# Attention heads: exponentials subtracted by halves between the maxima, and the second bank's sum moved to GpSimd

**Profiler page.** One profiled execution on the slowest core, in us unless ns is written; L12 is line 12 of the kernel. 1 busy time (PEld: TensorE's weight loads), 2 busy tenths in 40 slices (PEclk: granted clock), 3 DMA queues, 4 the chain that ended last, 5 costly groups with the idle time before them and its releaser, 6 DMA issues.

```text
span 3093.3 us, 35306 instructions
## 1 busy us (share of the span) xinstructions
PE 2862.6 (93%) x11664; PEld 2178.6 (70%) x11664; DVE 2208.7 (71%) x3038; ACT 1702.3 (55%) x2219; POOL 1420.7 (46%) x1119
## 2 busy tenths in 40 slices
PE   5998999989999899998999989999899998999988
PEld 4766786767776677666777668766687666876666
DVE  4777767767677676776767777677676776767765
ACT  2666436664366643765436754466544665446643
POOL 2567116660267602675036651366413664136731
PEclk9999999999999999999999999999999999999999
DMA  8333223322233212332133331343212432134210
GB/s 309 88 85 77 77 68 94 89 68 75 74 105 78 70 69 74 107 90 58 66 89 102 81 85 39 89 111 77 85 46 80 115 72 85 42 84 113 64 52 28
DMA packets 156517, 259.80 MB, mean 84 GB/s; under 512 B 68400, under 2 KB 68528, under 8 KB 152880
## 3 DMA queue, kind: packets, MB, share of 16 engines
q1 hardware_dynamic: 156336, 257.55, 29.5%
HBM read 131.41 MB, written 28.02 MB: 52 GB/s over the span
## 4 chain that ended last, share of the span: by engine, by line
PE 75%; DVE 8%; DMA 7%; issue 4%; ACT 3%; SPq 2%; POOL 1%; DVEq 0%; POOLq 0%; ACTq 0%
PE ps_misc L1423 9%; PE ps_s L1429 6%; PE ps_s L1430 6%; PE ps_acc L1506 6%; PE ps_misc L1371 6%; PE ps_acc L1491 6%; PE ps_misc L1373 6%; PE ps_misc L1372 5%; PE ps_s L1373 3%; PE ps_s L1372 3%; PE ps_s L1371 3%; DMA k_hl<-q_hh 3%; DVE mx_half L1075 2%; DMA x_r<-head_low 2%; PE ps_acc L1664 2%
## 5 line engine op out<-in xcount | busy, mean ns | idle before, releaser
L816 ACT ACTIVATE eh<-ps_s 128x1024 fp32r<-128x1024 f32 (+1 forms) x640 | 602.2, 941 | 676.1 <-PE ps_s L1430 520.2
L1075 DVE TENSOR_REDUCE mx_half<-ps_misc 128x1 f32<-128x512 f32 x992 | 674.3, 683 | 268.7 <-PE ps_misc L1423 262.6
L1121 DVE TENSOR_TENSOR el<-ps_s,eh 128x1024 fp32r<-128x1024 f32 (+1 forms) x640 | 710.6, 1110 | 156.4 <-ACT ps_s L819 127.3
L691 POOL TENSOR_TENSOR e_add<-e_add,eh 128x512 f32<-128x512 f32 x496 | 637.9, 1286 | 59.3 <-ACT eh L816 21.6
L819 ACT ACTIVATE ps_s<-ps_s 128x1024 f32<-128x1024 f32 (+1 forms) x640 | 598.5, 935 | 0.0
L1491 PE MATMUL ps_acc<-eh,v_all 128*128 128x512 f32 x1024 | 394.4, 399 | 9.7 <-ACT ha L862 9.7
L1423 PE MATMUL ps_misc<-k_hl,q_hh 128*128 128x512 f32 x736 | 334.7, 464 | 68.9 <-DVE mx_half L1075 40.9
L1429 PE MATMUL ps_s<-q_hh,k_hl 128*128 128x512 f32 x896 | 362.7, 405 | 15.1 <-DVE el L1121 9.4
L697 POOL TENSOR_TENSOR e_low<-e_add,e_high 128x512 fp32r<-128x512 f32 x128 | 164.8, 1288 | 444.9 <-issue 444.9
L1430 PE MATMUL ps_s<-q_lm,k_h 65*128 65x512 f32 x896 | 359.8, 402 | 0.0
L1423 PEld LDWEIGHTS ps_misc<-k_hl,q_hh 128*128 128x128 f32 x736 | 224.5, 309 | 181.9 <-DVE mx_half L1075 96.2
(11 more groups left out here) (168 smaller groups left out, 5304.7 us busy)
## 6 DMA issues: line engine op xcount, KB each, us to landing
w_qk<-qk_hl SPq DMA_DIRECT2D x70, 512.0 KB, 3.5
w_v<-v_hl SPq DMA_DIRECT2D x22, 1024.0 KB, 6.9
x_in<-in_x SPq DMA_DIRECT2D x8, 2048.0 KB, 7.7
x_mid<-in_x SPq DMA_DIRECT2D x8, 2048.0 KB, 8.3
out<-x_mid SPq DMA_DIRECT2D x16, 1024.0 KB, 4.4
inverse<-rden_row SPq DMA_DIRECT2D x112, 128.0 KB, 2.9
k_hl<-q_hh SPq DMA_DIRECT2D x96, 128.0 KB, 2.2
k_hl<-q_lm SPq DMA_DIRECT2D x96, 128.0 KB, 2.3
```

The source lines that it names most:

```text
L691: added(nc.gpsimd.tensor_tensor(e_add[:], e_add[:], e[:, half(a)].bitcast(F32), ALU.add))
L816: nc.scalar.activation(eh[i % 2][:, 0:width], src, ACT.Exp, scale=scale).then_inc(e_hi, 1)
L1075: drain(nc.vector.reduce_max(mx_half[h % 2][:, t, n : n + 1], misc(pair), AX_X), what)
L1121: nc.vector.tensor_tensor(el[i % 2][:, 0:width], src, eh[i % 2][:, 0:width].bitcast(F32), ALU.subtract).then_inc(emptied, 1)
```

**Timings so far.**

| what | value |
|---|---|
| median of three runs | 3091.93 us (3090.68 to 3096.94) |
| profiled execution, its own time and its span | 3095.12 us, 3093.3 us |
| TensorE busy | 2862.6 us (93%), granted clock 0.991 |
| VectorE busy | 2208.7 us (71%) |
| ScalarE busy | 1702.3 us (55%) |
| GpSimd busy | 1420.7 us (46%) |
| one exponential, rounded (L816), in full (L819) | 941 ns, 935 ns on average |
| subtraction into `el` (L1121) | 1110 ns on average |
| row of maxima (`q_lm<-mx`), from issue to landing | 1.9 us |
| low key transfer (`k_hl<-q_lm`), from issue to landing | 2.3 us |

**Computes.**

```python
xn = group_norm(x, norm_w, norm_b)
qkv = jnp.einsum('bchw,oc->bohw', xn, qkv_w)
q, k, v = jnp.split(qkv.reshape(Bx * NUM_HEADS, 3 * head_dim, N), 3, axis=1)
attn = jnp.einsum('bct,bcs->bts', q * scale, k * scale)
attn = jax.nn.softmax(attn, axis=-1)
h = jnp.einsum('bts,bcs->bct', attn, v)
h = jnp.einsum('bchw,oc->bohw', h.reshape(Bx, Cx, Hx, Wx), proj_w) + proj_b[None, :, None, None]
return h + x
```

**Patch.** VectorE subtracts the exponentials in two halves, one behind each half of the maximum. Bank B is copied by ScalarE into `hb`; DMAs bring both halves of `ha` to the partitions of `hf`, and GpSimd adds all of it once per head. ScalarE runs the full exponential right behind the rounded one, and takes the head's high part one tile later. The sync engine's queue is reordered. The projection has one group of matmuls to a tile, in twelve tiles, not two in six.

```diff
+def unit_of(i):
+    h, j = divmod(i, ST)
+    if h + 2 < HEADS and j < 5:
+        return ("qk", h + 2, 0, KT - 1) if j == 0 else ("qk", h + 2, 1, j - 1)
+    if h + 3 < HEADS:
+        return ("qk", h + 3, 0, j - 5)
+    if 0 <= i - PROJECT_FROM < 2 * len(PROJECT):
+        return (*PROJECT[(i - PROJECT_FROM) // 2], (i - PROJECT_FROM) % 2)
...
+            def move_a(b, h, n):
+                done = b * LAST + h
+                sp.wait_ge(a_taken, b * UNITS + NH * h + n + 1)
+                if n == 0:
+                    if done:
+                        sp.wait_ge(h_added, done)
+                    sp.dma_start(ha_other[0:D, :], ha[D:P, half(0)]).then_inc(moved[0], 16)
+                else:
+                    sp.dma_start(ha_other[D:P, :], ha[0:D, half(1)]).then_inc(moved[1], 16)
+                    sp.wait_ge(moved[0], 16 * (done + 1))
+                    sp.dma_start(ha[D:P, half(0)], ha[D:P, half(1)]).then_inc(moved[2], 16)
...
                 for h in range(HEADS):
+                    if h:
+                        move_a(b, h - 1, 1)
                     if h + 2 < HEADS:
                         move_high(b, h + 2, 0)
                     if h:
                         spread_denominators(b, h - 1, 1)
+                    if h > 1:
+                        place_head(b, h - 2)
                     if h + 2 < HEADS:
                         move_low(b, h + 2, 0)
                     max_row(b, h, 1)
...
-                    if h > 1:
-                        place_head(b, h - 2)
                     if h + 2 < HEADS:
                         twin_q(b, h + 2, 0)
                     if h:
                         return_inverses(b, h - 1)
+                    if h < LAST:
+                        move_a(b, h, 0)
...
-                def add_rest(h, n):
-                    pool.wait_ge(b_added, b * UNITS + NH * h + n + 1)
...
+                def merge_head(h):
+                    c, done = half(h % 2), b * LAST + h
+                    for i in range(3):
+                        pool.wait_ge(moved[i], 16 * (done + 1))
+                    nc.gpsimd.tensor_tensor(hf[:, c], ha[:, half(0)], ha_other[:], ALU.add).then_inc(h_added, 1)
...
+                    nc.gpsimd.tensor_tensor(hf[:, c], hf[:, c], hb[:], ALU.add).then_inc(b_added, 1)
...
                         if i + 1 < HEADS * ST:
                             head_exp_high(b, i + 1)
+                            head_exp_full(i + 1)
...
-                        if i + 1 < HEADS * ST:
-                            head_exp_full(i + 1)
-                        if h > 1 and j == 0:
-                            head_hi(h - 2)
-                        if h and j == 0:
-                            copy_denominators(h - 1, 1)
-                        if j == QT:
-                            copy_denominators(h, 0)
+                        if h and j == 0:
+                            copy_b(h - 1, 1)
+                        if j == QT:
+                            copy_b(h, 0)
+                        if h > 1 and j == 1:
+                            head_hi(h - 2)
...
-                        if h and j == 1:
-                            add_b(h - 1, 1)
-                        if j == QT + 1:
-                            add_b(h, 0)
+                        if h == LAST and j == QT + 1:
+                            add_b()
...
                         if maximum:
                             row_max(b, *maximum, only=0)
...
-                        head_exp_lo(h, j)
+                        head_exp_lo(h, j, 0)
...
+                        if maximum:
+                            row_max(b, *maximum, only=1)
+                        head_exp_lo(h, j, 1)
                         if h and j == 2:
                             invert_denominators(h - 1)
-                        if maximum:
-                            row_max(b, *maximum, only=1)
```

More of the change, by code:

```diff
@@ L63 @@
 PIECES = tuple((n, slice(i * HALF // 2, (i + 1) * HALF // 2)) for n in range(NH) for i in range(2))
[L67 to L71, removed]
+PROJECT_FROM = 5 * ST + 5
+PROJECT = (("proj", 0, 0), ("proj", 1, 0), ("proj", 2, 0), ("proj", 2, 1), ("proj", 3, 0), ("proj", 3, 1))
+LAST_PROJECT = PROJECT[-1]
 TAIL = (
@@ L155, in psum_uses @@
                 add(("s", *divmod(h * ST + j + 1, ST)))
-            for unit in units(h, j):
-                if unit and unit[3] == 0:
-                    add(unit[:3])
+            unit = unit_of(h * ST + j)
+            if unit and unit[3] == 0:
+                add(unit[:3])
     for n in range(NH):
@@ L255, in attention_kernel @@
         w_p_0 = sb("w_p", [P, 2, C], F32R)
-        w_p_2 = sb("w_p2", [P, 2, C], F32R)
         w_qk = [sb(f"w_qk{i}", [P, 2, KT, P], F32R) for i in range(2)]
@@ L266, in attention_kernel @@
         ha = sb("ha", [P, N])
+        ha_other, hb = sb("ha_other", [P, HALF]), sb("hb", [P, HALF])
         head_high = sb("head_high", [P, HALF], F32R)
@@ L308, in attention_kernel @@
         e_added, add_hi, add_lo = sem("e_added"), sem("add_hi"), sem("add_lo")
+        moved = [sem(f"moved{i}") for i in range(3)]
+        wp2_loaded, wp2_read, tail_rest = sem("wp2_loaded"), sem("wp2_read"), sem("tail_rest")
         h_added, h_scaled, h_hi, h_lo, h_in = (sem(n) for n in ("h_added", "h_scaled", "h_hi", "h_lo", "h_in"))
@@ L348, in den_row @@
         def den_row(h):
-            return k_h1_f[h % 2][3 * P // 4 : 3 * P // 4 + 1, :]
+            return k_h1_f[h % 2][3 * P // 4 : 3 * P // 4 + 1, half(1)]
         def tail_columns(i):
@@ L386, in attention_kernel @@
         hl = [hl_0[:], x_r[:, 1, :], x_r[:, 3, :], q_hh[0]]
-        w_p = [w_p_0[:], chunk(3), w_p_2[:], q_lm[0]]
+        w_p = [w_p_0[:], chunk(3), xl[:, KT - 1, :], q_lm[0]]
         w_p = [t if len(t.shape) == 3 else t.rearrange("p (a n) -> p a n", a=2) for t in w_p]
@@ L525, in spread_denominators @@
                 sp.wait_ge(b_taken, b * UNITS + NH * h + n + 1)
-                sp.dma_start(den_c[:, n * QT : (n + 1) * QT], den_row(h)[:, half(n)]).then_inc(den_spread[n], 16)
+                row = den_row(h) if n else hb[D : D + 1, :]
+                sp.dma_start(den_c[:, n * QT : (n + 1) * QT], row).then_inc(den_spread[n], 16)
+            def move_a(b, h, n):
[9 more added lines that the diff above has]
+                    sp.dma_start(ha[D:P, half(0)], ha[D:P, half(1)]).then_inc(moved[2], 16)
             def return_inverses(b, h):
@@ L566, in image @@
                     if h == LAST:
-                        wait_filled(b, ("s", LAST - 1, ST - 1))
-                        load_wp(3)
                         wait_filled(b, LAST_PROJECT)
                         load_wv1(0)
-                    if h > 1:
-                        place_head(b, h - 2)
                     if h + 2 < HEADS:
@@ L576, in image @@
                         return_inverses(b, h - 1)
+                    if h == LAST:
+                        load_wp(3)
+                    if h < LAST:
+                        move_a(b, h, 0)
                     if h + 2 < HEADS:
@@ L580, in image @@
                         load_wqk(h + 4)
+                    if h == 5:
+                        wait_filled(b, ("qk", LAST, 1))
+                        sp.dma_start(w_p[2].bitcast(F32), p_hl[2]).then_inc(wp2_loaded, 16)
                     if h == 5 and next_x is not None:
@@ L637, in _ @@
             sp.wait_ge(w2_out, (2 * KT + 2) * 16)
-            for p in (0, 2):
-                sp.dma_start(w_p[p].bitcast(F32), p_hl[p]).then_inc(wp_kept, 16)
+            sp.dma_start(w_p[0].bitcast(F32), p_hl[0]).then_inc(wp_kept, 16)
             sp.wait_ge(wv_out, 16)
@@ L698, in low_sum, with add_rest @@
                     pool.wait_ge(add_lo, unit + 1)
-                def add_rest(h, n):
-                    pool.wait_ge(b_added, b * UNITS + NH * h + n + 1)
[L703 to L706, removed]
+                def merge_head(h):
[3 more added lines that the diff above has]
+                    nc.gpsimd.tensor_tensor(hf[:, c], ha[:, half(0)], ha_other[:], ALU.add).then_inc(h_added, 1)
+                    pool.wait_ge(h_added, done + 1)
+                    pool.wait_ge(b_taken, b * UNITS + NH * (h + 1))
+                    nc.gpsimd.tensor_tensor(hf[:, c], hf[:, c], hb[:], ALU.add).then_inc(b_added, 1)
+                    pool.wait_ge(b_added, done + 1)
+                def add_rest():
+                    pool.wait_ge(tail_rest, NH * b + 1)
+                    c = half(1)
+                    nc.gpsimd.tensor_tensor(hf[D:P, c], hf[D:P, c], ha[D:P, half(0)], ALU.add).then_inc(tail_rest, 1)
+                    pool.wait_ge(tail_rest, NH * b + 2)
                 def scale_head(h):
                     pool.wait_ge(rden_back, 16 * NH * (b * LAST + h + 1))
-                    pool.wait_ge(h_added, b * UNITS + NH * (h + 1))
                     c = half(h % 2)
@@ L731, in image @@
                     add_tile(h, 1)
+                    add_tile(h, 2)
                     if h:
```

(94 more changed lines are left out.)

**Effect.** The edit cost 6.7% of the run time.

The changed kernel takes 3301.38 us (median; 3295.50 to 3306.14), against 3093.18 us for the kernel before on the same chip: a ratio of 1.0671 (95% interval 1.065 to 1.0692), or 208.2 us more, 26 us for each image.

The account below looks back on a forecast made before the run. TensorE was taken to bound the heads, slowed by VectorE: about 29.6 us a head, 25.5 of it matmuls. Gains against the later row gave likeliest 3 us more an image, about 23 over eight: 3115 us, range 3050 to 3165.

Parts of the forecast that it names:

- The chain to the row: Sync queue before tile 4's scores, from head 2 on: row lands about 9.1 us after tile 2's first exponential starts, scores 2.8 later.
- Heads 2 to 6 come out near even: Heads 2 to 6: the gain between maxima and the later scores of tile 4 about cancel, within 1 us.
- 2 to 3 us less for each head: Row maxima in each head: without VectorE's second-bank add and with half the subtraction behind each maximum, 2 to 3 us less.
- The matmuls' own 25.5 us: TensorE in a head: 112 matmuls at 0.228 us each need some 25.5 of about 29.6 us.
- VectorE's part: VectorE's 0.68 us add ahead of a maximum goes, twice a head; ScalarE's copies and two GpSimd adds fit into idle time.
- The spread projection: Projection matmuls spread over more tiles: worth about 1 us.
- The first and the last heads: Heads 0 and 1 gain about 2.5 us each; the last head, with few matmuls to hide the lateness, loses 3 to 4.
- 3 us more: Each image: ends between 5 us less and 7 us more, likeliest 3 us more, over eight images about 23.

**Why the prediction was right in direction and wrong in size.**

**The main cause.** From head 2 on, the sync engine's queue sent a finished head's four transfers ahead of the row of maxima that tile 4's scores need, and these transfers waited for a high part that ScalarE now takes only behind tile 2's exponentials. Put back together, these two moves alone bring the changed kernel from 3301.4 to 3033.3 us; made alone in the kernel before, they bring it from 3093.3 to 3269.0 us. Neither explains it singly: with only the queue's order put back the kernel took 3152.3 us, with only the high part put back 3087.3 us. Against 3033.3 us the late high part alone thus costs 119 us, the queue's order alone 54, both together 268. The late high part does harm in two ways, through the queue and through GpSimd, whose sums stand behind the low part.

**The chain to the row: right.** The prediction added up exponentials, high part, low part, four transfers, the low key and the landing to 9.1 us from the start of tile 2's rounded exponential, and had the scores begin 2.8 us later against the tile than before. In head 2 of the fifth image, that is 1760.30 to 1769.45, 9.15 us. From the first scores made in tile 1 to those of tile 4 it was 7.78 us before (1689.66 to 1697.44) and 10.52 after (1758.93 to 1769.45): 2.74 us more. Those first scores, before and after:

```profile
1689.66 0.39 PE L1429 MATMUL ps_s<-q_hh,k_hl 128*128 128x512 f32 x1
...
1758.93 0.40 PE L1470 MATMUL ps_s<-w_v 128*128 128x512 f32 x1
```

**"Heads 2 to 6 come out near even": the step that failed.** The prediction set the 2.8 us against a gain of 2 to 3 us in each head and had heads 2 to 6 even within 1 us. Measured between the copies of the denominators, heads 2 to 4 of the fifth image took 29.45, 29.48 and 29.42 us before and 34.92, 34.74 and 33.65 after; heads 2 to 6 together took 25.2 us more, which is nearly all that an image lost. Three terms were wrong:

- The 2.8 us were set against the whole gain of a head. But part of that gain lies ahead of tile 4's scores and is swallowed by the wait: TensorE is ready for them 6.73 us after tile 1's scores, 1.05 us sooner than before, and so stands 3.8 us. The loss must be counted from where TensorE is ready; the wait was 4.1 us on average over 49 waits.
- The clock had no term. After the 3.8 us standstill the granted clock was 0.62 and 0.53 in the next two windows of 4 us, the lower level of 1.2 GHz, and 14 matmuls took 6.12 us, where 0.23 us each would be 3.2. Over the whole kernel, the span is 262.2 us longer than with both moves put back: TensorE is idle 170.0 us longer (the waits on this row are 195.2 us more, other waits less), and it is busy 92.2 us longer with the same 11664 matmuls, at a mean granted clock of 0.951 against 0.986. The Trainium skill, "TensorE: Matmul & The Clock Gate", section "HAM oscillation — how this bites in real kernels", tells of waits on DMAs after which the following matmuls start at half rate; this trace agrees, with 0.43 us between matmuls after the wait and 0.23 elsewhere.
- "2 to 3 us less for each head" was too much. With both moves put back, heads 2 to 4 took 27.82, 28.04 and 28.16 us: 1.4 us less than before. The matmuls' own 25.5 us are not reached; that kernel still waits 55.2 us in 48 waits for the row of the next head's first scores, where the kernel before waited 0.6 us once. The prediction had no term for this row; why it comes late was not tried.

In sum for head 2: 27.82 us with both moves put back, plus 3.8 and 2.9, is 34.5 us; 34.92 was measured. The prediction had about 29.6.

**VectorE's part: right in kind.** The waits of the heads' maxima that the profile puts down to VectorE and to the transfers of k (51.9 and 34.4 us before) are no longer among TensorE's waits, and the copies and GpSimd's adds did fit: GpSimd was busy for 1420.7 us before and 1420.4 after. So the rest of the change, taken together, is worth 60 us here, 1.95%, once tile 4's row and the high part are in time; no run takes its parts singly.

**The spread projection: left open.** About 1 us had been said for it. With both moves put back, heads 5 and 6 took 32.60 and 27.23 us, before 29.14 and 32.36: together 1.7 us less, but that holds VectorE's gain as well.

**The first and the last heads.** Head 1 of the fifth image took 28.01 us after and 29.94 before, 1.9 us less where 2.5 had been said. The last head waits for its row longest, 5.9 us, where a loss of 3 to 4 had been said.

**What "3 us more" for an image became:** 26 us. The likeliest time was 3115 us, the top of the range 3165; the lateness of the row was right, but it was balanced against a gain that it had partly eaten and that was too large, and the slow matmuls after a standstill had no price.

**What to carry to other kernels.**

Before a transfer that waits is moved ahead of others in an in-order queue, look at what each one behind it is needed for, and count the lateness from the moment at which the consumer is ready in the faster schedule, not from the old one. Where the consumer is TensorE, look up the granted clock after each standstill and price the slow matmuls behind it as well. When a change of many parts loses, put back the ordering moves first: here two of them hid a gain of 2%.

**What the runs showed of the hardware that was not expected.**

Not every standstill cost the clock. With only the queue's order put back, TensorE stood still for 1.51 us in a head, and the clock in the windows before, at and behind it was (columns: us, then busy us (x instructions) of PE, PEld, DVE, ACT, POOL, granted clock, DMA share, GB/s):

```profile
1702.00:1706.00 4.00, 2.54 (x11) 1.69 (x9) 2.08 (x4) 1.03 (x2) 3.77 (x4) 1.00 0.47 109
1706.00:1710.00 4.00, 3.95 (x15) 2.63 (x15) 2.92 (x5) 3.23 (x4) 3.77 (x4) 1.00 0.30 60
```

It stayed at the full 2.4 GHz; after 3.80 us in the changed kernel it fell to 1.2 GHz. The traces' clock records show the same throughout: in 45 of the changed kernel's 49 waits of this kind the clock fell during the wait or soon after, and the four others lasted 2.93 to 2.95 us; with only the queue's order put back, it fell after none of 63 standstills of 1.0 to 1.6 us. Length alone doesn't decide: in the kernel before, it fell after five of 58 standstills that short, all at the end of an image's heads. So the two moves together cost more than the waits that they bring: 170.0 us of idle time and 92.2 us of slower matmuls.
